# A four-layer gated cross-attention network on one core: whole 128-wide transposes in the third layer, one-hot tables padded to 128 rows, fewer and wider shift transfers, and unread products ahead of some TensorE work

### What does this kernel compute?

```python
x = x + jnp.tanh(g_xattn[0]) * _L0_xattn_ref(_layernorm(x), ctx_1024, ...)
x = x + jnp.tanh(g_ffn[0]) * _L0_ffn_ref(_layernorm(x), ...)
...
def _L2_xattn_ref(x, mem_seq, mem_mask, rms_scale, q_w, kv_w, out_w):
    NUM_HEADS, NUM_KV, HEAD_DIM, WIDTH = (4, 1, 32, 128)
    xn = _rmsnorm(x, rms_scale)
    mn = _rmsnorm(mem_seq, rms_scale)
    q = jnp.einsum('BTD,NDH->BTNH', xn, q_w)
    kv = jnp.einsum('BSD,cKDH->cBSKH', mn, kv_w)
    k, v = (kv[0], kv[1])
    q = _apply_rope(q, q_pos) * HEAD_DIM ** (-0.5)
    k = _apply_rope(k, k_pos)
    logits = jnp.einsum('BTKGH,BSKH->BKGTS', q, k)
    masked = jnp.where(mem_mask[:, None, None, None, :], logits, MASK_FILL)
    probs = jax.nn.softmax(masked, axis=-1)
    enc = jnp.einsum('BKGTS,BSKH->BTKGH', probs, v)
    return jnp.einsum('BTNH,NHD->BTD', enc, out_w)
```

### Which lines change?

1. In the third layer, queries and keys are laid out in tables of 128 columns with zeros, the mask fill and the ones already in their columns, and each is turned by whole 128x128 transposes. The separate products that filled the second strip, the writes of single rows into the turned tables, and the transfers of the mask row go. ScalarE copies all 128 partitions in one instruction. The zeros and ones of the query table are written by GpSimd ahead of the query's rotation.
2. The shift goes to its two strips in one transfer in the third layer (four before) and in two in the others (four before).
3. The one-hot tables and the tables multiplied with them (selb, pickb, small_parts) have 128 partitions, filled up with zeros, and the products contract over all of them.
4. Wherever the play has TensorE standing for more than 0.5 us before a stage that claims a bank, and its busy share near by is under 0.55, products of 512 bf16 columns are issued into that bank, as many as fill half of the gap at 0.213 us each. The stage overwrites them.
5. The estimates and the priorities of the play differ, so the order of the work on every engine is another.

The lines taken out and put in, by hunk, without their context and without the hunks that only follow from them; a line that is only "..." stands for lines left out:

```diff
@@ -128,35 +128,37 @@
-LEAD = [[277.4, 280.3, 275.9, 278.4, 283.5, 1082.8, 306.8, -285.0],
...
-FAVOUR = {"again": 56.1, "bias": 20.8, "choose": 1.8, "consts": 92.9, "deep": -58.6, "deep_out": -45.0, "divide": 45.1, "expand": -3.4, "fetch": -19.0,
...
-
-
-COST = {"load": [("SP", .4), ("PE", .27), ("ACT", .27), ("DVE", 1.56), ("POOL", .67)], "mask": [("SP", .4)], "fetch": [("SP", .8)], "consts": [("SP", 3)],
+LEAD = [[279.5, 281.2, 278.7, 279.6, 318.6, 1300.3, 259.4, 176.7],
...
+QUIET, GAP, SHARE, FILLER, WINDOW = 0.55, 0.5, 0.5, .213, 3.4133
+SAME = 0.0
+FAVOUR = {"again": 138.3, "bias": 29.3, "choose": 9.0, "consts": 13.4, "deep": -60.4, "deep_out": -18.6, "divide": 68.0, "expand": -5.3, "fetch": 6.1,
...
+
+
+COST = {"load": [("SP", .4), ("PE", .27), ("ACT", .27), ("DVE", 1.56), ("POOL", .67)], "mask": [("SP", .4)], "fetch": [("SP", .6)], "consts": [("SP", 3)],
-        ("kv", 2): [("PE", .39), ("DVE", 2.75)],
+        ("kv", 2): [("PE", .39), ("DVE", 1.9)],
-        "k_flip": [("PE", .44), ("ACT", .91)], ("k_flip", 2): [("PE", .99), ("ACT", .65)],
-        "stats": [("DVE", 1.17), ("POOL", .67)], ("stats", 2): [("DVE", 1.17), ("POOL", 2.6)], "plus": [("POOL", .69)], ("plus", 2): [("POOL", 1.9)],
+        "k_flip": [("PE", .44), ("ACT", .91)], ("k_flip", 2): [("PE", .24), ("ACT", .27)],
+        "stats": [("DVE", 1.17), ("POOL", .67)], ("stats", 2): [("DVE", 1.17), ("POOL", 2.6)], "plus": [("POOL", .69)], ("plus", 2): [("POOL", 1.5)],
-        "q_flip": [("PE", .44), ("ACT", .91)], ("q_flip", 2): [("PE", 2.09), ("ACT", 1.07)],
+        "q_flip": [("PE", .44), ("ACT", .91)], ("q_flip", 2): [("PE", .49), ("ACT", .49)],
@@ -175,7 +177,7 @@
-LANDS = {"consts": CONSTS, "load": 4, "mask": 4, "fetch": 4, "shift_flip": 3.4, "store": 2}
+LANDS = {"consts": CONSTS, "load": 4, "mask": 4, "fetch": 4, "shift_flip": 2.1, "store": 2}
@@ -204,16 +206,12 @@
-    if kind in ("weigh", "shift_flip") or (kind == "choose" and l != 1) or (kind in ("k_flip", "q_flip") and l == 2):
+    if kind in ("weigh", "shift_flip") or (kind == "choose" and l != 1):
-    if kind == "spread":
-        return "low", "low"
-    if (kind in ("expand", "inner") and l == 2) or kind == "fore" or (kind == "outer" and l == 0):
-        return "low", "whole"
@@ -252,7 +250,7 @@
-                "max": [(of("q_flip", l, last), "ACT"), (of("k_flip", l, last), "ACT")] + ([(of("bias", 0), "POOL")] if l == 0 else [(of("plus", 2), "POOL")] if l == 2 else []),
+                "max": [(of("q_flip", l, last), "ACT"), (of("k_flip", l, last), "ACT")] + ([(of("bias", 0), "POOL")] if l == 0 else []),
@@ -271,6 +269,7 @@
+                "query": [(of("plus", 2), "POOL")] if l == 2 else [],
@@ -517,6 +518,7 @@
+            began[s, eng] = begins
@@ -531,6 +533,25 @@
+        self.fill(began, ended)
+
+    def fill(self, began, ended):
+
+        self.fillers = {}
+        spans = [(began[s, "PE"], ended[s, "PE"]) for s in self.orders["PE"]]
+
+        def busy(lo, hi):
+            return sum(max(0, min(e, hi) - max(b, lo)) for b, e in spans) / WINDOW
+
+        ready = self.orders["PE"].index(("fold", 0, 0))
+        for i, (s, (b, e), (_, before)) in enumerate(zip(self.orders["PE"][1:], spans[1:], spans)):
+            if i < ready:
+                continue
+            uses = [use for use, _, _ in psum_uses(s)]
+            if uses and b - before > GAP:
+                least = min(busy(b - WINDOW, b), busy(b, b + WINDOW), busy(b - WINDOW / 2, b + WINDOW / 2))
+                if least < QUIET:
+                    self.fillers[s] = uses[0], int((b - before) * SHARE / FILLER)
@@ -546,7 +567,7 @@
-        small_parts = sb("small_parts", [3 * E, P + FF], BF16)
+        small_parts = sb("small_parts", [P, P + FF], BF16)
@@ -560,8 +581,8 @@
-        selb = sb("selb", [E, E * P], BF16)
-        pickb = sb("pickb", [16, 2 * P], BF16)
+        selb = sb("selb", [P, E * P], BF16)
+        pickb = sb("pickb", [P, 2 * P], BF16)
@@ -576,6 +597,8 @@
+        mrow8 = sb("mrow8", [P, BATCH * NT], U8)
+        mfill = sb("mfill", [P, BATCH, NT])
@@ -591,7 +614,6 @@
-        mrow8 = each("mrow8", [P, SEQ], U8)
@@ -605,9 +627,9 @@
-        k2 = each("k2", [P, NT, MD])
+        k2 = each("k2", [P, NT, P])
-        nm2 = each("nm2", [P, NT, MQ])
+        nm2 = each("nm2", [P, MQ, NT])
@@ -618,14 +640,14 @@
-        ohT = each("ohT", [3 * E, SEQ], BF16)
+        ohT = each("ohT", [P, SEQ], BF16)
-        q2 = [t[:, :, :].rearrange("p t (h d) -> p t h d", h=MQ) for t in brief]
+        q2 = biasT
@@ -749,7 +771,7 @@
-            def half_turn(dve, ch, f, tmp, dst, cname, sname, nh):
+            def half_turn(dve, ch, f, tmp, dst, out, cname, sname, nh):
@@ -759,7 +781,8 @@
-                return V.tensor_tensor(dst, dst, tmp, ALU.add)
+                copies = list(out.shape)
+                return V.tensor_tensor(out, dst.to_broadcast(copies), tmp.to_broadcast(copies), ALU.add)
@@ -779,6 +802,7 @@
+                        sp.dma_start(mrow8[:, :].rearrange("p (b t) -> p b t", t=NT), dram["mrow"].rearrange("b (t p) -> p b t", p=P), allow_slow_non_contiguous=True).then_inc(const_in, 16)
@@ -791,21 +815,14 @@
-                        for r in range(2):
-                            sp.dma_start(mrow8[b][STK * r + MD:STK * r + MD + 1, :], dram["mrow"][row:row + 1]).then_inc(sem["row_in", b], 16)
-                            for t in range(NT):
-                                for r in range(2):
-                                    at_row, n = STK * r + MD + 1, MQ * t + 2 * r
-                                    sp.dma_start(q2T[b][at_row:at_row + 1, :, t * P:(t + 1) * P], mT2[b][n:n + 2, :]).then_inc(sem["shift_in", b], 16)
+                            sp.dma_start(q2T[b][MD + 1:STK + MD + 2:STK, :, :], mT2[b][:, :]).then_inc(sem["shift_in", b], 16)
-                            for r in range(2):
-                                for part in range(2):
-                                    at_row = STK * r + KD + part
-                                    n = 16 * r + 8 * part
-                                    sp.dma_start(qT[b][at_row:at_row + 1, :, :], mT[b][n:n + 8, :]).then_inc(sem["shift_in", b], 16)
+                            for part in range(2):
+                                at_row = KD + part
+                                sp.dma_start(qT[b][at_row:at_row + STK + 1:STK, :, :], mT[b][16 * part:16 * part + 16, :]).then_inc(sem["shift_in", b], 16)
@@ -818,6 +835,11 @@
+                pool.memset(selb[:, :], 0.0)
+                pool.memset(pickb[:, :], 0.0)
+                pool.memset(small_parts[:, :], 0.0).then_inc(setup_zero, 1)
+                for b in range(ROWS):
+                    filled = pool.memset(ohT[b][:, :], 0.0)
@@ -831,6 +853,13 @@
+                filled.then_inc(setup_pool, 1)
+                for b in range(ROWS):
+                    filled = pool.memset(k2[b][:, :, :], 0.0)
+                filled.then_inc(setup_pool, 1)
+                pool.wait_ge(setup_pool, 3)
+                for b in range(ROWS):
+                    filled = pool.memset(k2[b][:, :, :].rearrange("p t (r c) -> p t r c", r=2)[:, :, :, MD + 1:MD + 2], 1.0)
@@ -875,8 +904,8 @@
-                            ch.link(pool.memset(q2T[b][MD:MD + 2, :, :], 1.0))
-                            pool.memset(q2T[b][STK + MD:STK + MD + 2, :, :], 1.0).then_inc(sem["q_ones"], 1)
+                            ch.link(pool.memset(q2[b][:, :, :], 0.0))
+                            pool.memset(q2[b][:, :, :].rearrange("p t (h c) -> p t h c", h=MQ)[:, :, :, MD:MD + 1], 1.0).then_inc(sem["q_ones"], 1)
@@ -956,11 +986,7 @@
-                        act.wait_ge(sem["kT_ps"], at("kT_ps", s))
-                        for r in range(2):
-                            rows = slice(STK * r, STK * r + MD)
-                            ins = act.activation(k2T[b][rows, :], bank("kT_ps", s)[rows, 0:SEQ], ACT.Copy)
-                        ins.then_inc(sem["kT"], 1)
+                        evac(k2T[b], "kT_ps", bank("kT_ps", s)[:, 0:SEQ], "kT")
@@ -968,12 +994,7 @@
-                        src = bank("qT_ps", s)[:, :].rearrange("p (h q) -> p h q", h=2)
-                        act.wait_ge(sem["qT_ps"], at("qT_ps", s))
-                        for r in range(2):
-                            rows = slice(STK * r, STK * r + MD)
-                            ins = act.activation(q2T[b][rows, :, :], src[rows, :, :], ACT.Copy)
-                        ins.then_inc(sem["qT"], 1)
+                        evac(q2T[b], "qT_ps", bank("qT_ps", s)[:, :].rearrange("p (h q) -> p h q", h=2), "qT")
@@ -1058,6 +1079,11 @@
+                    if s in plan.fillers:
+                        use, n = plan.fillers[s]
+                        claim(pe, use, s)
+                        for _ in range(n):
+                            mm(bank(use, s)[:, 0:512], identb[:, :], selb[:, 0:512], skip_group_check=True)
@@ -1096,8 +1122,7 @@
-                                pe.transpose(bank("kT_ps", s)[0:MD, t * P:(t + 1) * P], k2[b][:, t, :], ident)
```

(84 more changed lines are left out.)

4 lines of the change are left out of this document (2 added, 2 removed), and 14 rows, old and new, of the table LEAD.

### What does the profiler show before the change?

The page is one execution under the profiler, slowest core; times in us unless marked ns, Lnnn a source line. Parts: engine busy times, 40 slices in busy tenths (PEclk is TensorE's granted clock), DMA queues, the critical chain, the costliest instruction groups (busy, mean ns, idle before and its releaser), DMA issues.

```text
span 1019.3 us, 19907 instructions
## 1 busy us (share of the span) xinstructions
PE 897.2 (88%) x7572; PEld 599.6 (59%) x7572; DVE 750.6 (74%) x1849; ACT 512.7 (50%) x813; POOL 304.5 (30%) x324
## 2 busy tenths in 40 slices
PE   3688778889899999998999779789888899999997
PEld 3443456545676777874476334475456676887644
DVE  6799989888657444678838999989785757458671
ACT  2582644455442434326886656544645344433666
POOL 4512056454342301110144021654634332101100
PEclk8898978799897989997999998987999899999979
DMA  9100000000000000000001000000000000000000
GB/s 322 50 2 2 2 1 1 1 4 2 1 1 2 1 2 1 2 7 7 28 28 42 3 2 2 1 1 2 3 3 1 1 1 2 2 1 2 2 7 17
DMA packets 11743, 14.29 MB, mean 14 GB/s; under 512 B 1604, under 2 KB 10716, under 8 KB 11396
## 3 DMA queue, kind: packets, MB, share of 16 engines
q1 hardware_dynamic: 11552, 12.88, 3.9%
q10 hardware_dynamic: 100, 0.14, 0.1%
HBM read 11.55 MB, written 1.05 MB: 12 GB/s over the span
## 4 chain that ended last, share of the span: by engine, by line
PE 58%; DVE 26%; ACT 7%; issue 6%; POOL 1%; DMA 1%; ACTq 0%; DVEq 0%
PE banks L1056 52%; DVE nm_row L1529 6%; DVE probs L1548 3%; PE banks L744 3%; ACT probs L1005 3%; DVE xn_row L1484 1%; PE banks L1110 1%; DVE st_row L1372 1%; DVE mv_row L1374 1%; ACT qT_row L922 1%; DVE wide L1617 1%; PE banks L1127 1%; DMA probs<-in_small 1%; DVE qr_row L726 1%; ACT wide L1035 1%
## 5 line engine op out<-in xcount | busy, mean ns | idle before, releaser
L1529 DVE TENSOR_REDUCE nm_row<-banks 128x4 f32<-128x1024 f32 (+1 forms) x192 | 209.4, 1125 | 19.1 <-PE banks L1056 18.1
L1005 ACT ACTIVATE probs<-banks 128x1024 f32<-128x1024 f32 (+1 forms) x144 | 128.3, 929 | 45.3 <-PE banks L1056 44.6
L838 POOL TENSOR_TENSOR rstd_row<-rstd_row,neghalf 128x2 f32<-128x2 f32 x66 | 47.7, 722 | 306.9 <-DVE rstd_row L1479 242.3
L1056 PE MATMUL banks<-probs,vpad 128*32 128x256 f32 (+1 forms) x1536 | 107.1, 400 | 14.6 <-ACT probs L1000 11.9
L1056 PE MATMUL banks<-wide,c 128*128 128x256 f32 x512 | 119.1, 386 | 0.0
L1056 PE MATMUL banks<-kT_row,qT_row 48*128 48x256 bf16 (+2 forms) x896 | 93.2, 298 | 14.5 <-ACT probs L1005 5.8
L1056 PEld LDWEIGHTS banks<-wide,c 128*128 128x128 f32 x512 | 94.6, 190 | 15.7 <-issue 0.6
L1056 PE MATMUL banks<-qT_row,kT_row 50*128 50x256 bf16 (+2 forms) x896 | 88.9, 298 | 16.6 <-ACT probs L1005 6.8
L1000 ACT ACTIVATE probs<-probs 128x1024 f32<-128x1024 f32 x64 | 67.2, 1054 | 54.0 <-DVE probs L1548 52.6
L1056 PEld LDWEIGHTS banks<-kT_row,qT_row 48*128 48x128 bf16 (+1 forms) x896 | 37.7, 111 | 73.9 <-issue 52.0
L838 POOL TENSOR_TENSOR kss_row<-kss_row,neghalf 128x32 f32<-128x32 f32 x8 | 44.4, 5544 | 122.7 <-DVE kss_row L728 122.7
(11 more groups left out here) (226 smaller groups left out, 1647.7 us busy)
## 6 DMA issues: line engine op xcount, KB each, us to landing
c<-in_c SPq DMA_DIRECT2D x1, 2500.0 KB
wide<-in_mask SPq DMA_DIRECT2D x8, 256.0 KB, 2.8
qT_row<-mT_row SPq DMA_DIRECT2D x96, 4.0 KB
c<-in_c SPq DMA_DIRECT2D x1, 1194.5 KB
xn_row<-in_ctx SPq DMA_DIRECT2D x8, 128.0 KB, 3.8
x_row<-in_x SPq DMA_DIRECT2D x8, 128.0 KB, 2.6
late<-in_late SPq DMA_DIRECT2D x2, 512.0 KB, 14.9
out<-x_row SPq DMA_DIRECT2D x8, 128.0 KB, 1.9
```

The source lines that it names most:

```text
L838: return pool.tensor_tensor(t, t, neghalf[:, 0:n], ALU.pow)
L1005: act.activation(dst[:, :, 0:w], src[:, :, 0:w], ACT.Exp, scale=1.0 if l == 2 else HD ** -0.5).then_inc(sem["probs"], 1)
L1056: return pe.matmul(dst, lhsT, rhs, start=start, stop=stop, **kw)
L1529: V.tensor_reduce(nm[b][:, t, :, 2 * jp:2 * jp + 2], ps[:, :, :, 0:kn], AX.X, ALU.max, negate=True).then_inc(sem["max"], 1)
```

### How long did it take before?

| | before |
|---|---|
| time, median of 3 | 1016.82 us (1016.78 to 1017.49) |
| profiled execution, its own time | 1021.1 us |
| its span | 1019.3 us |
| mean granted TensorE clock | 0.913 |
| PE busy | 897.2 us (88%) |
| DVE busy | 750.6 us (74%) |
| ACT busy | 512.7 us (50%) |
| POOL busy | 304.5 us (30%) |
| chain that ended last | PE 58%, DVE 26%, ACT 7%, issue 6% |

### What did the forecast say?

TensorE was taken to bound most of the kernel, busy 897.2 us of 1019.3 us. Terms of 14 + 2 + 1 + 3 = 20 us took 1016.8 us to about 997 us, range 980 to 1015 us.

### Faster or slower?

Change in run time: -4.5%.

| | before | changed |
|---|---|---|
| time, median | 1017.15 us (1016.78 to 1018.15, 4 runs) | 973.81 us (968.59 to 978.72, 4 runs) |
| ratio, 95% interval | | 0.9553 (0.9503 to 0.9604) |
| span of the profiled execution | 1019.3 us | 977.0 us |
| granted TensorE clock | 0.913 | 0.951 |
| PE busy | 897.2 us | 854.6 us |

The kernel is 4.5% faster, 43 us. I had forecast 20 us and a time of at least 980 us, so the direction was right and the size was not.

A forecast was written before the change was run, and what follows sets the result against it.

The forecast's parts named there:

- Padded tables: Products over the one-hot tables: column counts stay the same, so padding should cost TensorE nothing; no gain counted.
- Whole transposes: Third layer's second strip: 21.0 us of TensorE work removed, two thirds of it, 14 us, off the end.
- VectorE's writes: Single-row writes of 5.7 and 4.4 us go, small copies come, some 8 us net; at 26% share 2 us.
- Transfers: Shift transfers fall by more than half; TensorE mostly finds other rows' work while they fly; 1 us.
- Unread products and clock: Where TensorE stands, they may hold the granted clock up; VectorE is busier where it sank, so 3 us net.
- The new order: Order of work on the engines: can move a few microseconds either way, counted as zero.
- My strongest way to a slower kernel: Unread products and bank waits stand ahead of ready work, some 30 us on the path, 1025 us; slower had chance 0.11.

### Why the direction was right and the size wrong

The main cause of the 43 us is work and lost overlap taken from TensorE, by the whole transposes and the padded tables; the unread products add little on balance. With the whole transposes, the padded tables and the fewer transfers, but with the old order and no unread products, the kernel took 987.68 us against 1025.01 us for the kernel before beside it, ratio 0.9657 (0.9584 to 0.9729), which is 35 us of the 1017 us. Alone, the whole transposes gave a ratio of 0.9783 (0.9734 to 0.9832), 22 us, and the padded tables 0.9822 (0.9770 to 0.9874), 18 us. All three kernels also ran at a somewhat higher granted clock than the kernel before (both together 0.917 to 0.927 against 0.903 to 0.914; the transposes 0.911 to 0.925 and the padding 0.915 to 0.933, against 0.906 to 0.920). Single executions of one kernel differ by about 6 us for each 0.01 of clock; an estimate from them for equal clock is 26 us for both together, 19 us for the transposes and 8 us for the padding. So some of the gain comes with the clock, and whether the clock rose because of the change is not shown.

**Padded tables: counted as free and as nothing, they gave 18 us.** This is the step that failed most. I reasoned that the column counts stay and so the durations stay, and they do: a product of 256 columns over 24 partitions lasts 0.28 us, and over 128 partitions too. What changes is when the next product may start. Between two bias products of the third layer's feed-forward lie 3.86 us before and 3.58 us padded. There are 32 such places; in the first layer's feed-forward 16 places go from 2.13 to 1.90 us; and 16 blocks of one-hot products release the next work 0.97 us after their start with 8 partitions and 0.87 us with 128. An estimate from these rows: 32 x 0.28 + 16 x 0.23 + 16 x 0.10 = 14 us of TensorE's time. TensorE's busy time fell by 19.2 us and the kernel's time by 18 us (13 to 23 us by its interval), some 8 us of it at equal clock by the estimate above. The Trainium skill states the rule in "TensorEngine Tiling (Array Packing)", section Key Properties: "Changing tiling mode (not just tile) drains the TensorE". By that rule a product over 24 partitions between products over 128 pays twice, once on each side, and the trace agrees: behind the bias product the next block starts after 0.20 against 0.12 us, and from there to the next bias product it takes 3.66 against 3.46 us. The weights of the narrow product are loaded only 0.01 us before it starts; those of the whole one are loaded 0.22 us ahead, under the running block. The kernel before had told it: its host program names these stages "low" and charges 0.1 us for a change of mode. I read those lines and drew nothing from them.

**Whole transposes: the total was right, partly by luck, and the discount somewhat too large.** I took 21.0 us off TensorE for the products that filled the second strip and let two thirds of it through, 14 us; with 2 us for VectorE's writes that made 16 us. In the timeline the queries of one batch row hold TensorE from 293.63 to 295.82 us before and from 287.72 to 288.16 us with whole transposes, 1.75 us less, and the keys from 287.87 to 288.96 us before and from 281.52 to 281.79 us after, 0.82 us less, together 20.6 us over eight rows. But the records of the products overlap: start to start each removed product took 0.34 us (293.83 to 294.17 us), 16 us for all 48 of them. The rest came from a thing that I had held constant: a transpose that stays takes 0.11 us in a row of whole ones and took 0.20 us between the strips' products. The time fell by 22 us (17 to 27 us by its interval), 19 us by the estimate for equal clock, against my 16 us. So two thirds was too little here. It is no general rule, since of the padding's 14 to 19 us of TensorE's time only some 8 us came through at equal clock.

**Transfers: 1 us forecast, not separated.** The transposes alone (22 us) and the padding alone (18 us) already sum to 40 us, against 35 us (28 to 43 us by the interval) for both together with the fewer transfers. They were not run by themselves.

**Unread products and clock: the balance was as small as forecast, the reason stays open.** I counted 3 us, since VectorE is the busier engine where the clock sinks. Without them the changed kernel took 981.55 us at a granted clock of 0.922 to 0.932, ratio 0.9576 (0.9506 to 0.9645); with them 973.81 us and 974.38 us at 0.951 to 0.968, ratios 0.9553 and 0.9538. The difference is 0.2 to 0.4% by the ratios and inside the intervals; its size stays open. That the products lift the clock is shown: in the stretch from 50 to 200 us the granted clock is 0.95 with them and 0.88 without, and put into the kernel before they lift the mean from 0.91 to 0.95, where they gave 1.0% (ratio 0.9897, 0.9826 to 0.9968). Two things can keep the return small. In that stretch VectorE works 140 of 150 us either way. And the products are themselves 39.3 us of TensorE work, 40.1 us in the kernel before. At 6 us for each 0.01, a clock that is 0.03 higher would go with some 20 us, an estimate beyond the clocks that any one kernel spans; most of that must then be paid for by the products. The runs do not separate the two. The higher clock of the changed kernel's page, 0.951 against 0.913, looks like the cause of the whole gain and is not: without the unread products it falls to 0.922 to 0.932, and nearly all of the gain stays.

**The new order: counted as zero, it gave 0.6 to 0.8%.** With the old estimates and priorities the four times are 985 to 993 us, with the new ones 977 to 984 us, both without unread products. That is 6 us between the medians, at clocks of 0.917 to 0.927 and 0.922 to 0.932.

So of the 23 us that I missed, the padding is the largest part (18 against 0), then the new order (6 against 0) and the transposes (22 against 16). These single effects do not add up exactly: together they come to more than the whole change gives.

My strongest way to a slower kernel, unread products in front of ready work, did not come: even alone in the kernel before they gained.

### What carries over to other kernels?

When TensorE is near 90% busy, look in the timeline at the start of the instruction behind a small product, not at the small product's own duration: a change in the number of partitions between neighbours cost about 0.1 us on each side and another 0.1 us inside the block behind it here, and filling tables with zeros to 128 partitions gave 1.8% with no change in the products' own durations. A granted clock that rises beside a gain is not yet its cause: take the clock's own prop away and see whether the time returns. It is not yet innocent either: compare executions at equal clock before you put a whole difference down to the work.

### What did the runs show of the hardware that I had not expected?

- Products of the same columns last the same over 24 and over 128 partitions (0.28 us), but the neighbours of the 24-partition one lose overlap: 3.86 against 3.58 us from one to the next. Its weights are loaded 0.01 us before it, those of the whole one 0.22 us before it. In the changed kernel, going back to the narrow products added 10.3 us to PE busy and about 1% to the time.
- In the strips, a transpose of 32 columns and the fp32 product beside it (two records) came every 0.55 us (2.19 us for four pairs), while four whole transposes of 128 columns take 0.44 us. Here cutting a transpose into strips cost more than it saved in columns.
- Unread products lifted the granted clock by 0.03 to 0.04 in both kernels and still gave only 1.0% in one and 0.2 to 0.4%, within the uncertainty, in the other.
- Executions of one kernel on one chip differed in granted clock by up to 0.018 and in time by up to 14 us, about 6 us for each 0.01 of clock.
